# Attention values as two 64-row halves in blocks, eight numerator buffers, and an output stage four tiles ahead

## The edit

- The value product of a 128-key chunk is split into two contractions over 64 rows (partitions 0 to 63 and 64 to 127). A block of four steps is done in two parts: "straight" (rows 0 to 63 for head 0, rows 64 to 127 for head 1) and "crossed" (the other way round). The two matmuls of a pair stand on different rows of the array and write different banks. There are 16 value matmuls per step where there were 8.
- The loop goes two steps at a time: scores of i+2, one part of a block of values, scores of i+3, then the side work of both steps. At i % 32 == 4 the first step's side work comes ahead of the values.
- Values run at least four steps behind, so `pt` has eight buffers where it had four, and `quotient` of a unit comes at step 1 of the next unit.
- Room for the buffers comes from single buffers for `wq`, `wv`, `oq`, two for `ots`, and small tiles put into a shared area; the weights of the next pair are loaded later.
- The output stage keeps four tiles of `sg` and eight of `a` where it had two and four, and its loads are issued four tiles ahead.
- ACT_LAG goes from 4 to 6, and the mask gathers wait 4 steps more.

```diff
-RING = 4
+RING = 8
-ACT_LAG = 4
+ACT_LAG = 6
-        if kc == 2 and u > 0:
+        if kc == 4 and u > 0:
             self.due.append(u - 1)
...
-        for i in range(NS):
-            if i % NKC != 1 and i:
-                tensor_values(e, i - 1)
-            if i + 2 < NS:
-                tensor_scores(e, i + 2)
-            side.step(i)
-            if i % NKC == 1:
-                tensor_values(e, i - 1)
-        tensor_values(e, NS - 1)
+        for i in range(0, NS, 2):
+            m, crossed = divmod(i - 4, 4)
+            first_of_unit = i % NKC == 4
+            tensor_scores(e, i + 2)
+            if first_of_unit:
+                side.step(i)
+            if m >= 0:
+                tensor_values(e, m, crossed // 2)
+            tensor_scores(e, i + 3)
+            if not first_of_unit:
+                side.step(i)
+            side.step(i + 1)
+        tensor_values(e, NS // 4 - 1, 0)
+        tensor_values(e, NS // 4 - 1, 1)
...
+        if crossed:
+            e.wait_ge(sem["p_half"], m + 1)
+        else:
+            e.wait_ge(sem["a_ex"], 4 * m + 4)
+            if m:
+                e.wait_ge(sem["p_av"], 4 * m)
...
-        for h in range(2):
-            if kc == 0 and u > 0:
-                e.wait_ge(sem["v_fl"], 2 * (u - 1) + h + 1)
-            for c in range(4):
-                m = e.matmul((PA, PB)[h][:, c * 128:c * 128 + 65], pt[:, i % RING, h * 512 + c * 128:h * 512 + (c + 1) * 128],
-                             vt[:, p % 2, kc, h * VW:h * VW + 65], start=(kc + c == 0), stop=(kc == NKC - 1 and c == 3), skip_group_check=True)
-        m.then_inc(sem["p_av"], 1)
+        for i in range(4 * m, 4 * m + 4):
+            kc = i % NKC
+            for c in range(4):
+                for r, h in ((0, 1), (1, 0)) if crossed else ((0, 0), (1, 1)):
+                    k = slice(64 * r, 64 * r + 64)
+                    mm = e.matmul((PA, PB)[h][:, c * 128:c * 128 + 65], pt[k, i % RING, h * 512 + c * 128:h * 512 + (c + 1) * 128],
+                                  vt[k, p % 2, kc, h * VW:h * VW + 65], start=(kc + c + crossed == 0),
+                                  stop=(kc == NKC - 1 and c == 3 and crossed == 1), skip_group_check=True)
+            if crossed:
+                mm.then_inc(sem["p_av"], 1)
+        if not crossed:
+            mm.then_inc(sem["p_half"], 1)
...
-            if kc == NKC - 1:
-                quotient(u)
+            if u and kc == 1:
+                quotient(u - 1)
             side.step(i)
+        quotient(NU - 1)
...
         for n in range(NQT):
-            if n >= 2:
-                e.wait_ge(sem["v_y"], 2 * (n - 1))
-            e.dma_start(out=sgt[n % 2], in_=sg_scr[n * 128:(n + 1) * 128, :]).then_inc(sem[f"dSG{n % 2}"], 16)
             if n >= 4:
-                e.wait_ge(sem[f"dY{n % 4}"], 16 * (n // 4))
-            e.dma_start(out=at[n % 4], in_=a_scr[n * 128:(n + 1) * 128, :]).then_inc(sem[f"dA{n % 4}"], 16)
+                e.wait_ge(sem["v_y"], 2 * (n - 3))
+            e.dma_start(out=sgt[n % 4], in_=sg_scr[n * 128:(n + 1) * 128, :]).then_inc(sem[f"dSG{n % 4}"], 16)
+            if n >= 8:
+                e.wait_ge(sem[f"dY{n % 8}"], 16 * (n // 8))
+            e.dma_start(out=at[n % 8], in_=a_scr[n * 128:(n + 1) * 128, :]).then_inc(sem[f"dA{n % 8}"], 16)
```

More of the change, by code:

```diff
@@ L216 @@
 SEMS = (
-    "a_bt a_c a_ex a_fex a_h a_ht a_own a_r a_r1 a_rm a_sin a_th a_zt dA0 dA1 dA2 dA3 dBS dBX "
[3 rows of a table removed]
+    "a_bt a_c a_ex a_fex a_h a_ht a_own a_r a_r1 a_rm a_sin a_th a_zt dA0 dA1 dA2 dA3 dA4 dA5 dA6 dA7 dBS dBX "
[3 rows of a table added]
     "p_vb v_b v_b2 v_bs v_dig v_fl v_g v_gw v_hn v_idx v_mq v_mv v_nh v_oh v_own v_pos v_pr "
@@ L267, in build_program @@
     pt = sb("pt", [128, RING, 1024], BF16)
-    fr = sb("fr", [128, 2, 512], F32)
-    r_q = sb("r_q", [128, 512], BF16)
-    r_s = sb("r_s", [128, 512], BF16)
+    fr = sb("fr", [128, 512], F32)
+    r_qs = sb("r_qs", [128, 1024], BF16)
+    r_q, r_s, r_u = r_qs[:, 0:512], r_qs[:, 512:1024], r_qs.bitcast(F32)
     bb = sb("bb", [128, 1536], F32)
@@ L273, in build_program @@
     dinv = sb("dinv", [128, 2, 8], F32)
-    oq = sb("oq", [128, 2, 4, 128], BF16)
-    ots = sb("ots", [128, 4, 512], BF16)
+    oq = sb("oq", [128, 4, 128], BF16)
+    ots = sb("ots", [128, 2, 512], BF16)
     wk = sb("wk", [128, 2, CC, 128], BF16)
-    wq = sb("wq", [128, 2, CC, 128], BF16)
-    wv = sb("wv", [128, 2, CC, 128], BF16)
+    wq = sb("wq", [128, CC, 128], BF16)
+    wv = sb("wv", [128, CC, 128], BF16)
     idbf = sb("idbf", [128, 128], BF16)
@@ L302, in build_program @@
     tk = sb("tk", [128, 16], F32)
[L303 to L308, removed]
     tokf = sb("tokf", [128, NT], F32)
-    ridx = sb("ridx", [128, NT], F32)
     tokhl = sb("tokhl", [128, 2 * NT + 1], BF16)
@@ L346, in build_program @@
     diag = fb(21, 128)
+    mhi, mtie, msel = fb(22, NT), fb(22.0625, NT), fb(22.125, NT)
+    mtmp, rank, ridx = ff(22.25, NT), ff(22.375, NT), ff(22.5, NT)
+    crep = fb(22.625, 128)[0:32]
     oh = [fb(56 + k, KSEL) for k in range(4)]
@@ L385, in build_program @@
     ot = [fb(k, 7 * 512).rearrange("p (c t) -> p c t", c=7) for k in (52, 20)]
-    sgt = [ff(4 * j, D) for j in range(2)]
-    at = [ff(k, D) for k in (8, 12, 16, 28)]
+    late = [w.rearrange("p c s -> p (c s)").bitcast(F32) for w in (cq, ckv)]
+    sgt = [ff(0, D), ff(4, D), late[0][:, 0:D], late[0][:, D:2 * D]]
+    at = [ff(k, D) for k in (8, 12, 16, 28)] + [late[0][:, 2 * D:3 * D], late[0][:, 3 * D:4 * D], late[1][:, 0:D], late[1][:, D:2 * D]]
     e10, e5, e11 = small[:, 3:4], small[:, 4:5], small[:, 5:6]
@@ L453, in q_turn @@
             for cc in range(CC):
-                m = e.matmul(b, wq[:, p % 2, cc, :], cq[:, cc, tb * 512:(tb + 1) * 512], start=(cc == 0), stop=(cc == CC - 1))
+                m = e.matmul(b, wq[:, cc, :], cq[:, cc, tb * 512:(tb + 1) * 512], start=(cc == 0), stop=(cc == CC - 1))
                 if cc == 1:
@@ L464, in v_turn @@
                 for cc in range(CC):
-                    m = e.matmul(b[:, h * 128:(h + 1) * 128], ckv[:, cc, tile * 128:(tile + 1) * 128], wv[:, p % 2, cc, :],
+                    m = e.matmul(b[:, h * 128:(h + 1) * 128], ckv[:, cc, tile * 128:(tile + 1) * 128], wv[:, cc, :],
                                  start=(cc == 0), stop=(cc == CC - 1))
@@ L473, in proj @@
             if p == 1:
-                e.wait_ge(sem["dUB"], 48)
+                e.wait_ge(sem["dUB"], 16)
             else:
-                e.wait_ge(sem[f"dUK{p % 2}"], 48 * (p // 2))
+                e.wait_ge(sem[f"dUK{p % 2}"], 16 * (p // 2))
             for n in range(NBLK):
                 yield from k_turn(p, n)
+                if n == 0:
+                    e.wait_ge(sem["dWV"], 16 * p)
                 yield from v_turn(p, n)
+                if n == 1:
+                    e.wait_ge(sem["dWQ"], 16 * p)
                 if n % 2:
@@ L486, in tr @@
             for c in range(4):
-                m = e.transpose(b.bitcast(BF16)[:, c * 128:(c + 1) * 128], oq[:, u % 2, c, :], idbf)
+                m = e.transpose(b.bitcast(BF16)[:, c * 128:(c + 1) * 128], oq[:, c, :], idbf)
             m.then_inc(*t.up(sem["p_turn"]))
@@ L498, in outp @@
                     for pr in range(NP):
-                        src = ot[qb % 2][:, pr, c * 128:(c + 1) * 128] if pr < NP - 1 else ots[:, qb, c * 128:(c + 1) * 128]
+                        src = ot[qb % 2][:, pr, c * 128:(c + 1) * 128] if pr < NP - 1 else ots[:, qb % 2, c * 128:(c + 1) * 128]
                         m = e.matmul(b, src, wo[:, pr, hb * 512:(hb + 1) * 512], start=(pr == 0), stop=(pr == NP - 1))
@@ L793, in tensor_prog @@
         tensor_scores(e, 1)
-        for i in range(NS):
-            if i % NKC != 1 and i:
-                tensor_values(e, i - 1)
-            if i + 2 < NS:
-                tensor_scores(e, i + 2)
-            side.step(i)
-            if i % NKC == 1:
-                tensor_values(e, i - 1)
-        tensor_values(e, NS - 1)
+        for i in range(0, NS, 2):
[12 more added lines that the diff above has]
+        tensor_values(e, NS // 4 - 1, 1)
         side.finish()
     def tensor_scores(e, i):
+        if i >= NS:
+            return
         u, kc = divmod(i, NKC)
@@ L818, in tensor_scores, with tensor_values @@
         m.then_inc(sem["p_sc"], 1)
-    def tensor_values(e, i):
-        u, kc = divmod(i, NKC)
+    def tensor_values(e, m, crossed):
+        u, kc = divmod(4 * m, NKC)
         p, qb = unit(u)
-        e.wait_ge(sem["a_ex"], i + 1)
-        if kc % 4 == 0 and qb == 0:
-            e.wait_ge(sem["v_turn"], TURN[("v", p, kc // 4)])
-        for h in range(2):
+        if crossed:
[4 more added lines that the diff above has]
+                e.wait_ge(sem["p_av"], 4 * m)
+            if qb == 0:
+                e.wait_ge(sem["v_turn"], TURN[("v", p, kc // 4)])
             if kc == 0 and u > 0:
-                e.wait_ge(sem["v_fl"], 2 * (u - 1) + h + 1)
+                e.wait_ge(sem["v_fl"], 2 * u)
```

(85 more changed lines are left out.)

## What the kernel has to compute

```python
# s: attention over all 16 heads of 64, every query against every key
h = layernorm(xn)
q, k, v = heads(h @ w_down_q.T @ w_up_q.T), heads(h @ w_down_kv.T @ w_up_k.T), heads(h @ w_down_kv.T @ w_up_v.T)
q, k = rope(q), rope(k)
attn = softmax(q @ k.T / 8)
s = concat_heads(attn @ v) @ w_out.T + xn
# g: routed block; 511 of 4096 tokens are picked, masked attention (16 heads) and a GELU MLP on them
g = silu(ffn(xn))
return x + s * g
```

## The kernel as it stood

| | before |
|---|---|
| median of 3 runs | 1398.08 us |
| profiled execution: its own time, and the span of its slowest core | 1400.03 us, 1397.8 us |
| spans of the eight cores | 1370.8 to 1397.8 us |
| mean granted clock of TensorE | 0.968 to 0.979 |
| TensorE busy | 1249.4 us (89%) |
| ScalarE busy | 1194.8 us (85%) |
| VectorE busy | 840.7 us (60%) |
| last-ending chain, by engine | PE 64%, DVE 11%, ACT 10%, issue 8%, DMA 5% |
| first and last exponential of the main stage begin at | 154.9 us and 1364.7 us |

### Profiler output for the unedited kernel

The page is one execution under the profiler, slowest core; times in us unless marked ns, Lnnn a source line. Parts: engine busy times, 40 slices in busy tenths (PEclk is TensorE's granted clock), DMA queues, the critical chain, the costliest instruction groups (busy, mean ns, idle before and its releaser), DMA issues.

```text
span 1397.8 us, 39786 instructions; the slowest of 8 cores (1370.8 to 1397.8 us)
## 1 busy us (share of the span) xinstructions
PE 1249.4 (89%) x14164; PEld 709.1 (51%) x14164; DVE 840.7 (60%) x1813; ACT 1194.8 (85%) x1314; POOL 154.0 (11%) x186
## 2 busy tenths in 40 slices
PE   1899888888898899888889899999999999978996
PEld 1445455445564455554556555555555555544552
DVE  5888568748564666666664676475556466372334
ACT  4888778887797899889999999999988999998990
POOL 2111100034331100000010010020010000110000
PEclk9999999989998999999999999999999999989998
DMA  9842912139687222222353543384454250245666
GB/s 220 226 136 69 110 32 66 28 102 194 193 187 159 41 47 55 45 51 43 92 103 58 97 65 78 71 124 70 77 96 61 58 74 13 66 155 179 207 205 214
DMA packets 145531, 145.56 MB, mean 104 GB/s; under 512 B 74317, under 2 KB 116301, under 8 KB 144864
## 3 DMA queue, kind: packets, MB, share of 16 engines
q0 software_dynamic: 78096, 51.20, 24.9%
q1 hardware_dynamic: 66240, 89.15, 20.9%
q10 hardware_dynamic: 1008, 2.67, 0.6%
HBM read 136.77 MB, written 46.79 MB: 131 GB/s over the span
## 4 chain that ended last, share of the span: by engine, by line
PE 64%; DVE 11%; ACT 10%; issue 8%; DMA 5%; another core or an unknown queue 1%; DVEq 0%; ACTq 0%; SPq 0%; POOL 0%; POOLq 0%
PE PS L816 17%; ACT pt L1612 8%; PE PA L831 7%; PE PB L831 6%; PE PG L717 5%; PE PG L702 4%; PE PG L465 3%; PE PG L444 3%; PE PG L500 3%; PE PS L764 3%; DMA FA<-wdq_t 3%; PE PG L611 2%; DMA FA<-a_scr 2%; PE PG L454 2%; DVE r_q L857 1%
## 5 line engine op out<-in xcount | busy, mean ns | idle before, releaser
L1612 ACT ACTIVATE pt<-PS 128x1024 bf16<-128x1024 f32 x1024 | 1011.0, 1026 | 126.7 <-PE PS L816 82.1
L816 PE MATMUL PS<-qt,kt 64*128 64x512 bf16 x2048 | 409.0, 395 | 52.1 <-ACT pt L1612 47.4
L831 PEld LDWEIGHTS PA<-vt,pt 128*128 128x128 bf16 x4096 | 242.5, 99 | 201.4 <-issue 69.1
L831 PE MATMUL PA<-vt,pt 128*128 128x65 bf16 x4096 | 297.9, 196 | 5.8 <-DVE oq L925 3.1
L831 PE MATMUL PB<-vt,pt 128*128 128x65 bf16 x4096 | 295.8, 195 | 0.2
L831 PEld LDWEIGHTS PB<-vt,pt 128*128 128x128 bf16 x4096 | 197.6, 98 | 0.8
L816 PEld LDWEIGHTS PS<-qt,kt 64*128 64x128 bf16 x2048 | 102.7, 93 | 122.2 <-issue 73.4
L857 DVE CAST r_q<-PG 128x512 bf16<-128x512 f32 x112 | 77.1, 689 | 118.8 <-PE PG L444 50.5
L465 PE MATMUL PG<-wv,ckv 128*128 128x128 bf16 x1024 | 79.4, 222 | 3.9 <-DVE r_q L857 2.5
L702 PE MATMUL PG<-FA 128*128 128x512 bf16 x256 | 78.7, 389 | 4.7 <-DVE vt L900 2.9
L444 PE MATMUL PG<-ckv,wk 128*128 128x512 bf16 x256 | 77.7, 388 | 3.2 <-DVE r_q L857 3.2
(11 more groups left out here) (235 smaller groups left out, 1436.0 us busy)
## 6 DMA issues: line engine op xcount, KB each, us to landing
FA<-x SPq DMA_DIRECT2D x32, 512.0 KB, 4.6
bb<-x SPq DMA_DIRECT2D x32, 256.0 KB
sg_scr<-bb SPq DMA_DIRECT2D x32, 256.0 KB
a_scr<-bb SPq DMA_DIRECT2D x32, 256.0 KB
mt_scr<-FA SPq DMA_DIRECT2D x32, 256.0 KB
FA<-fw POOLq DMA_DIRECT2D x32, 256.0 KB, 4.8
FA<-fw POOLq DMA_DIRECT2D x8, 1024.0 KB, 10.9
FA<-sg_scr SPq DMA_DIRECT2D x16, 512.0 KB, 4.7
```

The source lines that it names most:

```text
L816: m = e.matmul(sb_[:, h * 512:(h + 1) * 512], kt[64 * h:64 * h + 64, p % 2, kc * 128:(kc + 1) * 128], qt[64 * h:64 * h + 64, p % 2, qb * 5 ...
L831: m = e.matmul((PA, PB)[h][:, c * 128:c * 128 + 65], pt[:, i % RING, h * 512 + c * 128:h * 512 + (c + 1) * 128], vt[:, p % 2, kc, h * VW:h ...
L1612: e.activation(pt[:, i % RING, :], s_bank(i), AF.Exp, scale=0.125).then_inc(sem["a_ex"], 1)
```

## A guess before measuring

TensorE was taken to bound the main stage, ScalarE close behind and setting the pace afterwards. About 65 us of ScalarE idle time and perhaps 5 us at the end were to go: 1398 - 70 = 1328 us, range 1295 to 1400.

## Timing with the edit

Slower: a run takes 2.3% more time than it did.

The changed kernel takes 1430.47 us (median of four runs, 1419.72 to 1435.35), the kernel before 1397.1 us beside it: a ratio of 1.0234, interval 1.0179 to 1.0288. The profiled execution took 1419.72 us, the shortest of the four, and that of the kernel before 1400.03 us, over its median, so sums read from the two show less than the full loss.

A forecast was written before the change was run, and what follows sets the result against it.

The forecast's parts named there:

- What sets the pace: Main stage: TensorE sets the pace with ScalarE close behind, busy 95 of 100 us; ScalarE needs 0.987 us a step.
- Two halves side by side: Value matmuls: a pair's two halves run side by side, adding no streaming, 16 pairs of 0.03 us in two steps.
- The rival that it named: Value matmuls: a pair takes 0.06 us, two steps 2.46 us, kernel near 1480 us; slower by over 1% given 0.18.
- Turns: TensorE between 128-row and 64-row work: about 0.1 us each, two turns left in two steps instead of four.
- The sum: TensorE over two full steps: 2.16 us before, 1.98 us after, against 1.97 us for ScalarE.
- some 65 us of ScalarE's idle time come back: Main stage: of the 126.7 us ScalarE idled ahead of exponentials, about 65 us return; unit-border and VectorE waits stay.
- The output stage: End of the kernel, TensorE busy 35 of 48 us: loads issued further ahead give perhaps 5 us.

## Afterwards

### Why the prediction was wrong

The prediction was 1328 us, 5% faster; 1430.5 us were measured, 2.3% slower.

- **What sets the pace.** It said: TensorE sets the pace and ScalarE is close behind. True from 1100 to 1200 us (100.00 and 95.04 us busy of 100), and taken for the whole stage. From 200 to 700 us ScalarE is busy for 79 to 92 of 100 us and TensorE for 84 to 89: there both wait, for each other and for VectorE. Its 0.987 us a step for ScalarE is an average as well: right behind each other, exponentials start 0.92 us apart.
- **Two halves side by side.** It said: 0.03 us a pair. Right. The rival that it named, 0.06 us a pair and 1480 us, is not what happened.
- **Turns.** It said: about 0.1 us for each turn between 128-row and 64-row matmuls, two of four saved in two steps. Right: two steps from scores to scores take 2.02 us, and 2.21 us with values over whole rows in the same order. The 0.54 us that it read from side work to the next scores stand in a step without values between the two; in a full step, 1.10 us, the side work takes 0.45 us up to the values. The sum didn't use the 0.54 us, and its 2.16 us for two steps before are 2.20 measured. (The Trainium skill, "TensorEngine Tiling (Array Packing)", Key Properties, says that changing the tiling mode drains TensorE. The trace agrees, with 0.19 us for two turns.)
- **The step that failed: some 65 us of ScalarE's idle time come back.** The idle time ahead of the exponentials rose by 45 us instead, from 126.7 to 171.7 us, and the main stage by 21 us. The sum added TensorE's work over two steps, 1.98 us, and held it against ScalarE's 1.97 us. It left out when within the two steps the scores are ready. Scores have two PSUM buffers. Before, a pair of scores started every 1.10 us; after, 0.73 us and 1.29 us behind the one before. The early one must wait until ScalarE frees its buffer and wins nothing: TensorE's idle time for ScalarE ahead of the scores is 70.9 us in the page after, and the page before has 47.4:

```profile
L816 PE MATMUL PS<-qt,kt 64*128 64x512 bf16 x2048 | 409.0, 395 | 52.1 <-ACT pt L1612 47.4
```

  The late one stands behind two portions of side work, and a wait for VectorE in either goes on to ScalarE. It also left out the numerator buffers, which the exponential of every fourth step now waits for: 57.1 us in the slowest core, where the kernel before waited 2.3 us for values.
- **The main cause, shown: TensorE takes the steps in twos.** With the old loop, one step at a time, and the rest of the change (buffers, weight loads, output stage) the kernel took 1392.5 us, 0.9968 of the kernel before. With only the steps taken in twos on top, values over whole rows and hardly later, it took 1435.8 us, 1.0280, which is 3.1% more. ScalarE's gaps of 0.5 us and more went from 76 to 114 us, ahead of even steps from 29 to 67 us. With only the values moved from one step behind to three, and with them the quotient, the transposes and ScalarE's side work, it took 1403.2 us, 1.0051 (0.8% over the old loop), a small second cause. When the side work was set apart, so that the odd scores stood behind the long stretch, the gaps moved to the odd steps (16 to 63 us) and the kernel took 1450.5 us. The steps in twos lose as much without blocks of four and with hardly a wait for a numerator buffer (2.5 us of long gaps, 43 in the changed kernel), so these waits are not the main cause; whether the changed kernel would gain by more buffers, or by its values ahead of the scores, no run tried. Nor did one try the half-rows with the steps one by one.
- **How a wait grows.** The prediction took the clock as given. In the 5 us ahead of a fall from 2.4 to 1.2 GHz TensorE was idle for 2.2 to 2.5 us in the mean of each of these kernels, against 0.4 to 0.7 us in 5 us of the stage, and falls went with its idle time: 14.9 a core at 104 us idle in the old loop, 21.5 at 137 us with the steps in twos, 23.5 at 183 us in the change. An example from the changed kernel, one wait of TensorE and the next of ScalarE in the timeline, and then windows of 5 us (us, busy us of PE, PEld, DVE, ACT, POOL, clock, DMA, GB/s):

```profile
651.89 1.49 PE L441 MATMUL PG<-ckv,wk 128*128 128x512 bf16 x3 [3.21 <-ACT pt L1635]
...
654.24 2.17 ACT L1635 ACTIVATE pt<-PS 128x1024 bf16<-128x1024 f32 x2 [3.29 <-PE PA L847]
```

```profile
646.00:651.00 5.00, 2.62 (x87) 1.85 (x79) 2.28 (x6) 4.75 (x5) 0.00 (x0) 0.98 0.58 81
651.00:656.00 5.00, 3.76 (x40) 1.60 (x41) 0.92 (x4) 1.64 (x2) 0.00 (x0) 0.50 0.02 3
656.00:661.00 5.00, 3.70 (x50) 2.24 (x51) 3.48 (x10) 1.83 (x3) 0.00 (x0) 0.50 0.08 26
661.00:666.00 5.00, 4.19 (x99) 2.76 (x99) 2.05 (x3) 5.00 (x6) 0.00 (x0) 1.00 0.01 3
```

  TensorE idles for 3.21 us, in 2.3 of which ScalarE still works; then the clock is at 0.50 for 10 us, and ScalarE, full before and after, is busy for 3.5 of them. Its first wait there, 3.29 us, is for values that free a numerator buffer and begins with TensorE idle, so the 10 us are not the clock's work alone. Against the old loop, the steps in twos cost 22 us near such falls (113.8 steps of 1.697 us for 80.0 of 1.652) and 16 us away from them (1.157 us a step for 1.139). That the falls follow the waits is read from their order in time; no run held the clock fixed, so how much of the 22 us is the clock's own stays open. With 51 us more of TensorE work in the short regular gaps the clock fell 22.8 times a core for 23.5, and the kernel took 21 us longer.
- **What the half-rows are worth.** Against whole rows in the same order they bring 26 us in the profiled stage away from the falls (1.152 to 1.123 us a step) and give 9 back near them. In the times nothing is left: 1429.3 us with whole rows, 1430.5 us with halves, with intervals that overlap. Of the 17 us, 3 are lost again behind the last exponential (29.3 us to the end for 26.1), and the profiled execution of the changed kernel lies 11 us under its median, that with whole rows 1 us above; so the 17 us may be no more than that.
- **The output stage.** Perhaps 5 us were forecast. With the old loop, the time from the start of the last exponential to the end is 24.3 us on every core, where it was 29.7 to 33.1 us, 31.1 in the mean: 7 us gained. The main stage is 6 us longer there, with a wait of 5.7 us for a weight load that comes later. The changed kernel keeps little of the gain, 27.7 to 31.1 us.

### What to carry to other kernels

Where two engines hand work over through two buffers, sums of busy time don't tell the pace; look at the distances between the handovers, the longest above all, and at what can wait inside it. Grouping work on the feeding engine made these distances uneven here (0.92 and 1.29 us for 1.10 and 1.10 with whole rows) and took ScalarE's long gaps from 76 to 114 us; the 0.19 us of switches that it saved in two steps with the half-rows did not pay for it. Take an instruction form and the order that it wants apart, in a run each, before both go in: here such runs showed what the sum could not.

### What the runs showed of the hardware

- Pairs of 64-row matmuls of 65 columns, each with a weight load of its own, start 0.03 us a pair apart, as one 128-row matmul of 65 columns does. Twice the instructions cost nothing that shows: 16 pairs and two scores take 0.71 us from scores to scores.
- Exponentials of 128x1024 that follow at once start 0.92 us apart, though each is recorded with 1.02 us; so busy time falls and idle time rises by the overlap when the same work is packed closer, and neither alone is time lost.
- The clock fell to 1.2 GHz behind long waits of TensorE (2.2 to 2.5 us idle of the 5 us ahead of a fall) and was hardly kept up by more matmuls in its short gaps (22.8 falls a core for 23.5).
